# Expert biases spread over 128 partitions, and the engines' queues in another order, in a cross-attention and soft-expert kernel

## The diff under test

The biases lie eight times over in 128 partitions, and `pick` has 128 rows; rows from 48 on are zero in the columns that are used, so the bias product adds the same values. One rounding by ACT takes the place of two. The biases load behind expert 0. The lo part of the second context moves from POOL to DVE, and those of the first context and of Wv from DVE to POOL. The queues of PE, ACT, DVE and POOL and the banks up to the first experts are in another order.

```diff
-    bd_in, bd_hi = own("bd_in", [3 * E, D]), own("bd_hi", [3 * E, D], F32R)
-    bd_parts, pick = own("bd_parts", [3 * E, D], F32R), own("pick", [3 * E, E], F32R)
+    bd_in, bd_parts = own("bd_in", [P, D]), own("bd_parts", [P, D], F32R)
+    pick = own("pick", [P, E], F32R)
...
     TURNS = (
-        ("k", 0, 0, 4), ("k", 0, 1, 5), ("k", 0, 2, 6), ("k", 0, 3, 7), ("k", 1, 2, 6), ("q", 0, 0, 7),
-        ("v", 0, 1, 6), ("q", 0, 1, 7), ("k", 1, 0, 6), ("k", 1, 1, 4), ("v", 0, 0, 6), ("v", 1, 1, 4),
+        ("k", 0, 0, 4), ("k", 0, 1, 5), ("k", 0, 2, 6), ("k", 0, 3, 7), ("k", 1, 0, 5), ("q", 0, 1, 7),
+        ("q", 0, 0, 5), ("k", 1, 3, 7), ("k", 1, 2, 5), ("v", 1, 0, 6), ("v", 0, 1, 7), ("k", 1, 1, 6),
...
# SP
-        sp.dma_start(bd_in[:], bd).then_inc(s_bd_in, 16)
...
         load_expert(0)
+        sp.dma_start(bd_in[:], bd).then_inc(s_bd_in, 16)
...
# PE, down(e)
-            pe.matmul(dst, pick[:, e:e + 1].to_broadcast([3 * E, P]), bd_parts[:], start=True, stop=False)
+            pe.matmul(dst, pick[:, e:e + 1].to_broadcast([P, P]), bd_parts[:], start=True, stop=False)
...
# PE, order
         first_keys(0, 2)
+        first_keys(0, 3)
         first_keys(1, 0)
         first_keys(1, 1)
         first_keys(1, 2)
         transpose_x()
-        first_keys(0, 3)
         first_keys(1, 3)
-        project_k(2)
+        project_k(0)
+        project_q(1)
         project_q(0)
-        project_v(0, 1)
+        project_k(3)
         scores(0, 0)
         scores(0, 1)
-        project_q(1)
-        project_k(0)
+        project_k(2)
+        project_v(1, 0)
+        scores(0, 2)
+        project_v(0, 1)
...
# ACT
-            copy(bd_parts[0:2 * E, :], bd_in[0:2 * E, :]).then_inc(s_bd, 1)
-            copy(bd_hi[2 * E:3 * E, :], bd_in[2 * E:3 * E, :]).then_inc(s_bd_hi, 1)
+            copy(bd_parts[:], bd_in[:]).then_inc(s_bd, 1)
...
         move_keys(0, 1)
-        move_keys(0, 2)
+        weight_hi(WV)
         move_x()
-        weight_hi(WV)
-        move_keys(1, 2)
+        move_keys(1, 0)
         move_queries(0)
-        round_biases()
         exps(0, 0)
         exps(0, 1)
         exps(0, 2)
-        move_values(0, 0)
+        round_biases()
         exps(0, 3)
...
# DVE
-            dve.wait_ge(s_bd_hi, 1)
+            dve.wait_ge(s_bd, 1)
             low = slice(2 * E, 3 * E)
-            lower(bd_parts[low, :], bd_in[low, :], bd_hi[low, :]).then_inc(s_bd, 1)
+            lower(bd_parts[low, :], bd_in[low, :], bd_parts[low, :]).then_inc(s_bd, 1)
             dve.wait_ge(s_ident, 2)
-            dve.tensor_tensor(pick[:], ident[0:3 * E, 0:E], ident[0:3 * E, 2 * E:3 * E], ALU.add).then_inc(s_pick, 1)
+            dve.tensor_tensor(pick[:], ident[:, 0:E], ident[:, 2 * E:3 * E], ALU.add).then_inc(s_pick, 1)
...
         weight_lo(WK)
+        move_keys(0, 0)
         norm_x()
-        context_lo(0)
-        move_keys(0, 0)
+        context_lo(1)
+        move_keys(0, 2)
         move_keys(0, 3)
-        weight_lo(WV)
+        move_queries(1)
...
# POOL
         one_over_std_x()
-        context_lo(1)
+        context_lo(0)
         scale_gain()
+        weight_lo(WV)
         residual_input()
...
# host
-    shared["bd"] = np.concatenate([given["bd"]] * 3)
+    shared["bd"] = np.concatenate([given["bd"]] * (P // E))
```

More of the change, by code:

```diff
@@ L173, in build @@
     s_cmax, s_diag, s_lowered, s_cexp = (pair_of_sems(n) for n in ("col_max_s", "diagonal_s", "logits_lowered", "comb_exp"))
-    s_ones, s_bd_hi, s_bd, s_pick = sem("ones_ready"), sem("bd_rounded"), sem("bd_parts_ready"), sem("pick_ready")
+    s_ones = sem("ones_ready")
+    s_bd, s_pick = sem("bd_parts_ready"), sem("pick_ready")
     s_part, s_tot_t, s_cinv = sem("comb_parts"), sem("comb_total_t"), sem("comb_inv_s")
@@ L504, in down @@
                 need(pe, s_eo[b], e - 1)
+            dst = bank(DOWN_BANKS[e % 2])[:, 0:D]
             if e == 0:
@@ L507, in down @@
                 pe.wait_ge(s_pick, 1)
-            dst = bank(DOWN_BANKS[e % 2])[:, 0:D]
-            pe.matmul(dst, pick[:, e:e + 1].to_broadcast([3 * E, P]), bd_parts[:], start=True, stop=False)
+            pe.matmul(dst, pick[:, e:e + 1].to_broadcast([P, P]), bd_parts[:], start=True, stop=False)
             if e < E - 1:
@@ L550, in _ @@
         transpose_x()
-        first_keys(0, 3)
         first_keys(1, 3)
-        project_k(2)
+        project_k(0)
+        project_q(1)
         project_q(0)
-        project_v(0, 1)
+        project_k(3)
         scores(0, 0)
         scores(0, 1)
-        project_q(1)
-        project_k(0)
+        project_k(2)
+        project_v(1, 0)
+        scores(0, 2)
+        project_v(0, 1)
         project_k(1)
-        scores(0, 2)
-        project_v(0, 0)
         scores(0, 3)
-        project_v(1, 1)
+        project_v(1, 2)
+        transpose_probs(0, 1)
         scores(1, 0)
-        transpose_probs(0, 1)
         transpose_probs(0, 2)
         transpose_probs(0, 0)
-        project_k(3)
         scores(1, 1)
+        project_v(1, 1)
         project_v(0, 2)
-        project_v(1, 2)
+        scores(1, 2)
+        project_v(0, 0)
+        transpose_probs(0, 5)
         transpose_probs(0, 3)
-        scores(1, 2)
-        transpose_probs(0, 5)
         transpose_probs(0, 4)
         scores(1, 3)
+        transpose_embeddings(1)
         attend_values(0, 0)
-        transpose_embeddings(1)
         transpose_probs(1, 1)
+        transpose_probs(1, 0)
         attend_values(0, 1)
-        transpose_probs(1, 0)
+        project_out(0, 0)
         transpose_probs(1, 2)
-        transpose_embeddings(0)
-        project_v(1, 0)
-        project_out(0, 0)
         transpose_probs(1, 4)
-        transpose_probs(1, 5)
         transpose_probs(1, 3)
         project_out(0, 1)
+        transpose_probs(1, 5)
         attend_values(1, 0)
         attend_values(1, 1)
+        transpose_embeddings(0)
         project_out(1, 0)
+        transpose_x2(0)
         project_out(1, 1)
-        transpose_x2(0)
+        transpose_embeddings(3)
         transpose_embeddings(2)
-        transpose_embeddings(3)
         route_logits(0, 0)
@@ L604, in _ @@
         transpose_maxima(0)
-        transpose_dispatch(0, 1)
         spread_rowmax(0)
@@ L609, in _ @@
         transpose_dispatch(1, 0)
-        gather_slots(0, 2)
-        gather_slots(0, 3)
+        transpose_dispatch(0, 1)
         transpose_maxima(1)
@@ L614, in _ @@
         gather_slots(1, 1)
+        spread_rowmax(1)
+        gather_slots(0, 2)
         transpose_dispatch(1, 1)
-        spread_rowmax(1)
+        gather_slots(0, 3)
         project_hidden(0, GATE)
@@ L629, in _ @@
         down(2)
+        combine(0, 0)
         combine(1, 0)
-        combine(0, 0)
         for e in range(4, E):
@@ L780, in _ @@
         exps(0, 2)
-        move_values(0, 0)
+        round_biases()
         exps(0, 3)
         move_probs(0, 1)
-        move_probs(0, 2)
-        move_keys(1, 3)
+        move_probs(0, 0)
         exps(1, 0)
+        move_values(1, 1)
         exps(1, 1)
-        move_probs(0, 3)
-        move_values(1, 2)
+        exps(1, 2)
+        move_values(0, 0)
+        move_probs(0, 4)
         move_probs(0, 5)
-        exps(1, 2)
-        move_attended(0, 0)
         exps(1, 3)
+        move_probs(1, 0)
+        down_hi(0)
         move_attended(0, 1)
+        move_probs(1, 2)
+        move_probs(1, 3)
+        move_probs(1, 5)
         move_embeddings(0)
[L796 to L799, removed]
         move_x2(0)
+        move_embeddings(3)
         move_embeddings(2)
-        move_embeddings(3)
         dispatch_exps(0, 0)
@@ L807, in _ @@
         dispatch_exps(1, 1)
+        move_rowmax(0)
+        move_dispatch(1, 0)
         move_slots(0, 1)
+        move_dispatch(0, 1)
         combine_exps(0, 0)
         down_hi(1)
-        move_slots(0, 2)
+        combine_exps(0, 1)
         down_hi(2)
-        move_slots(1, 1)
-        move_dispatch(1, 1)
-        combine_exps(0, 1)
         combine_exps(1, 0)
@@ L818, in _ @@
         hidden_gate(0)
+        move_slots(1, 3)
         hidden_hi(0)
@@ L1047, in _ @@
         weight_lo(WK)
+        move_keys(0, 0)
         norm_x()
-        context_lo(0)
-        move_keys(0, 0)
+        context_lo(1)
+        move_keys(0, 2)
         move_keys(0, 3)
-        weight_lo(WV)
+        move_queries(1)
         embedding_statistics(0)
         embedding_statistics(2)
-        move_values(0, 1)
[L1056 to L1061, removed]
+        embedding_statistics(4)
+        pair_max(0, 0)
+        embedding_statistics(6)
+        move_keys(1, 2)
+        move_keys(1, 3)
+        pair_inv(0, 0)
+        pair_max(0, 1)
+        move_values(1, 0)
+        pair_max(0, 2)
+        move_values(0, 1)
+        pair_inv(0, 1)
         move_keys(1, 1)
[L1063 to L1066, removed]
         pair_max(0, 3)
         pair_inv(0, 2)
-        move_values(1, 1)
         embedding_variance()
+        pair_max(1, 0)
+        move_probs(0, 2)
+        pair_max(1, 1)
+        move_values(1, 2)
```

(50 more changed lines are left out.)

## The program it belongs to

```python
def xattn(x, context):                      # x has been normalised
    q, k, v = split_heads(x @ Wq), split_heads(context @ Wk), split_heads(context @ Wv)
    attn = softmax(einsum('bhid,bhjd->bhij', q, k) * scale)
    out = einsum('bhij,bhjd->bhid', attn, v)
    return out.transpose(0, 2, 1, 3).reshape(...) @ Wo + bo

def ffn(x):                                 # x has been normalised
    x = layernorm(x, norm_g, norm_b)
    se = layernorm(slot_embeds, slot_g, slot_b) * scale
    logits = einsum('bnd,esd->bnes', x, se)
    dispatch = softmax(logits, axis=1)
    combine = softmax(logits.reshape(B, N, -1), axis=-1)
    slots = einsum('bnd,bnes->besd', x, dispatch)
    gate = gelu(einsum('besd,edf->besf', slots, Wg) + bg)
    up = einsum('besd,edf->besf', slots, Wu) + bu
    eout = einsum('besf,efo->beso', gate * up, Wd) + bd
    return einsum('bns,bso->bno', combine, eout)

x = x + xattn(layernorm(x), ctx)
x = x + ffn(layernorm(x))
```

## The kernel as it stood

| what | value |
| --- | --- |
| time before | 179.07 us, median of 3 runs (178.93 to 181.39) |
| profiled execution | 179.79 us; span of its slowest core (core 1) 178.2 us |
| spans of cores 0 to 7 | 174.8, 178.2, 174.5, 177.7, 176.7, 174.5, 177.8, 174.3 us |
| busy on core 1 | PE 164.1 us (92%), DVE 85.6, ACT 86.3, POOL 66.3 |
| chain that ended last | PE 85%, DMA 7%, ACT 2%, DVE 2% |
| PE's waits in the first 90 us, core 1 | Wk 3.5, ctxT_lo from POOL 2.5, ident 1.9, x2T 1.3, diagonal 0.4, slots 0.3, xn 0.2 us |
| the same, core 7 | Wk 2.6, ident 1.9, x2T 1.3, ctxT_lo from POOL 0.6, diagonal 0.4, slots 0.3 us |
| granted clock, core 1, 10 to 20 us | 0.85 (0.98 from 20 to 30 us, then 0.99 to 1.00) |

### Its profile

How to read it: one execution, slowest core, us unless ns; L and a number is a source line. 1 busy time by engine, 2 the same in 40 slices (tenths; PEclk the granted TensorE clock), 3 DMA queues, 4 the chain that set the end, 5 groups by cost and what they waited for, 6 DMA issues and landing times.

```text
span 178.2 us, 3692 instructions; the slowest of 8 cores (174.3 to 178.2 us)
## 1 busy us (share of the span) xinstructions
PE 164.1 (92%) x1167; PEld 139.6 (78%) x1167; DVE 85.6 (48%) x206; ACT 86.3 (48%) x213; POOL 66.3 (37%) x89
## 2 busy tenths in 40 slices
PE   1594999999999888999999999999999999999992
PEld 1352875766888885487999999999999999999961
DVE  0174387755545548856434254675243432452422
ACT  3036254566542556885542645374355554743310
POOL 1035025588752144670050504533354155234000
PEclk9999799999999999999999999999999999999999
DMA  3999506923617720000186787966776688200001
GB/s 49 264 264 286 170 0 207 408 98 80 279 44 313 248 105 0 6 0 0 30 328 229 234 290 309 295 230 212 325 249 220 258 343 256 97 4 0 0 0 52
DMA packets 4337, 30.22 MB, mean 170 GB/s; under 512 B 496, under 2 KB 1152, under 8 KB 2144
## 3 DMA queue, kind: packets, MB, share of 16 engines
q1 hardware_dynamic: 4032, 29.48, 47.5%
q10 hardware_dynamic: 288, 0.52, 1.1%
HBM read 29.77 MB, written 0.23 MB: 168 GB/s over the span
## 4 chain that ended last, share of the span: by engine, by line
PE 85%; DMA 7%; ACT 2%; DVE 2%; issue 1%; POOL 1%; SPq 0%; DVEq 0%; ACTq 0%; POOLq 0%
PE banks L495 32%; PE banks L312 9%; PE banks L314 7%; PE banks L313 6%; PE banks L478 4%; PE banks L540 4%; DMA x_in<-in_x 4%; PE banks L372 4%; PE banks L450 3%; PE banks L405 3%; DMA ctxT<-in_ctxT 3%; PE banks L418 3%; PE banks L509 3%; PE banks L356 2%; PE banks L429 2%
## 5 line engine op out<-in xcount | busy, mean ns | idle before, releaser
L495 PE MATMUL banks<-slots,weights_raw 128*128 128x128 f32 x512 | 59.8, 275 | 0.3 <-ACT dispatch L648 0.3
L495 PEld LDWEIGHTS banks<-slots,weights_raw 128*128 128x128 f32 x512 | 59.1, 192 | 1.3 <-issue 0.9
L1221 POOL TENSOR_TENSOR down_halves<-weights_raw,down_halves 128x512 fp32r<-128x512 f32 x30 | 37.4, 1270 | 55.3 <-ACT down_halves L648 55.3
L1031 DVE SCALAR_TENSOR_TENSOR hidden<-banks,col_in,gate 128x128 f32<-128x128 f32 x64 | 18.0, 343 | 35.9 <-PE banks L495 35.9
L739 ACT ACTIVATE gate<-banks,col_in 128x128 f32<-128x128 f32 x64 | 18.3, 369 | 13.5 <-PE banks L495 13.3
L648 ACT ACTIVATE hidden_hi<-hidden 128x512 fp32r<-128x512 f32 x15 | 9.5, 631 | 28.4 <-DVE hidden L1031 28.4
L312 PE MATMUL banks<-down_halves,hidden_hi 128*128 128x256 f32 x60 | 18.5, 308 | 0.0
L313 PE MATMUL banks<-down_halves,hidden_hi 128*128 128x256 f32 x60 | 16.9, 282 | 0.0
L314 PE MATMUL banks<-down_halves,hidden_lo 128*128 128x256 f32 x60 | 16.9, 282 | 0.0
L648 ACT ACTIVATE down_halves<-weights_raw 128x1024 fp32r<-128x1024 f32 x15 | 15.7, 1049 | 0.1
L844 DVE TENSOR_TENSOR hidden_lo<-hidden,hidden_hi 128x512 fp32r<-128x512 f32 x15 | 10.3, 690 | 10.6 <-ACT hidden_hi L648 10.6
(11 more groups left out here) (124 smaller groups left out, 240.4 us busy)
## 6 DMA issues: line engine op xcount, KB each, us to landing
weights_raw<-in_experts SPq DMA_DIRECT2D x16, 1536.0 KB, 7.1
se_in<-in_slot_embeds SPq DMA_DIRECT2D x1, 1024.0 KB, 8.4
w_raw<-in_Wk ACTq DMA_DIRECT2D x2, 256.0 KB, 6.0
Wq_s<-in_Wq SPq DMA_DIRECT2D x1, 512.0 KB, 4.5
w_raw<-in_Wv SPq DMA_DIRECT2D x1, 512.0 KB, 5.6
Wo_s<-in_Wo SPq DMA_DIRECT2D x1, 512.0 KB, 7.6
ctxT<-in_ctxT SPq DMA_DIRECT2D x2, 188.0 KB, 5.5
ctxT<-in_ctxT SPq DMA_DIRECT2D x1, 376.0 KB, 5.3
```

The costliest lines, as they stand in the source:

```text
L495: mm = pe.matmul(dst[:, f * R:f * R + R], wraw[:, e % RING, first:first + P], expert_slots(c, e), start=c == 0, stop=c == DC - 1)
L1031: done = dve.scalar_tensor_tensor(out=hid[:, e % 2, f, :], in0=bank(GATE_UP_BANKS[UP])[:, f * R:f * R + R], scalar=bias_of(e, UP, f), in1= ...
L1221: done = pool.tensor_tensor(wd[:, e % DOWN_RING, 1, part], source, raw(wd[:, e % DOWN_RING, 0, part]), ALU.subtract)
```

## On the chip

New time over old: 0.958, so faster.

The changed kernel takes 172.26 us (median of 4 runs, 171.6 to 172.28) against 179.2 us before (178.93 to 181.39): a ratio of 0.958, 95% interval 0.950 to 0.966; the two medians lie 6.9 us apart. Executions that something on the chip disturbed are left out of all comparisons, so some ratios rest on fewer executions than others.

What follows compares the result with a forecast made beforehand. The prediction took PE, busy 92% of the span, to bound the kernel. From 179.1 us it took 2.1 for rows, 0.8 for the wait and 0.4 for the clock, and added 0.4 for order: 176.2 us, range 173.8 to 178.8.

Steps and rivals of the forecast that it cites:

- 0.13 us for the row count: Bias product among expert matmuls: changing from 48 to 128 rows saves 0.13 us each, 2.1 us over 16 experts, all on path.
- the switch from float32 to float32r: First float32r product behind float32 matmuls: the change of type adds 0.16 us, which equal row counts would not remove.
- the shorter wait: Start, late cores: PE waits less for the second context's remainder, made by DVE in 0.93 us, not POOL's 1.77; saves 0.8 us.
- the clock: Start, up to the scores: a shorter PE gap may keep the clock up; counted as 0.4 us saved.
- The charge of 0.4 us for the new order: Engine queues: the new order can give back little and may bring new waits; 0.4 us added to the time.
- The forecast's way to a slower kernel: Scores: ACT stalls 2 us for late biases and 0.13 us isn't from rows; about 180 us, two stalls 183; slower given 0.05.

## Afterwards

### Why the forecast was wrong

**The main cause: a bias product of 48 rows between products of 128 rows costs PE 0.38 us more than one of 128 rows, 16 times.** The time fell from 179.2 to 172.26 us, and the rows of the bias product are most of it. The old kernel with 128 rows in that product, and nothing else of the change, took 0.971 of the old time (interval 0.960 to 0.982), and the part from its first expert to the end 95.4 us instead of 101.7. The new kernel with 48 rows in it took 177.5 us (0.991 of the old time, where the new kernel has 0.958), with 101.6 us for that part. It is all on PE, which waits in this stretch only 0.7 us near the very end. The rows of PE at one expert, before and after (start us, duration us; L495 are the products of the expert, L509 is the bias product, L312 and L313 follow it):

```profile
99.28 3.73 PE L495 MATMUL banks<-slots,weights_raw 128*128 128x128 f32 x32
102.94 0.38 PE L509 MATMUL banks<-bd_parts,pick 48*128 48x256 f32 x1
103.25 0.39 PE L312 MATMUL banks<-down_halves,hidden_hi 128*128 128x256 f32 x1
103.47 0.28 PE L313 MATMUL banks<-down_halves,hidden_hi 128*128 128x256 f32 x1
```

```profile
96.16 3.73 PE L495 MATMUL banks<-slots,weights_raw 128*128 128x128 f32 x32
99.65 0.36 PE L509 MATMUL banks<-bd_parts,pick 128*128 128x256 f32 x1
99.85 0.28 PE L312 MATMUL banks<-down_halves,hidden_hi 128*128 128x256 f32 x1
99.97 0.28 PE L313 MATMUL banks<-down_halves,hidden_hi 128*128 128x256 f32 x1
```

From the start of the group to L313 it is 4.19 us before and 3.81 after: 0.38 us, and 16 x 0.38 = 6.1 us.

**What the product's rows do.** With 64 rows the new kernel took 177.81 us and with 80 rows 171.67. So it isn't the rows left out that cost but the step between 64 and 80. In the timelines of 48 and 64 rows the weight loads of the bias product and of the product behind it start together with their matmuls; with 80 and 128 rows the load behind starts 0.12 us ahead of its matmul, hidden under the one before. The Trainium skill (TensorEngine Tiling (Array Packing), Key Properties) says that "Changing tiling mode (not just tile) drains the TensorE", and under Performance Considerations it names row tiling for contractions of up to 64. The runs agree with that rule if a product of 64 rows or fewer counts as another mode than its neighbours: the switch there and the switch back then show as 0.38 us together. That it is such a mode is an inference and not shown; the traces show the added time and the step.

**The term that failed: 0.13 us for the row count, 2.1 us over 16 experts.** The forecast was 176.2 us. It named the row count as the cause and had its direction right, but the term measured 0.38 us, 6.1 in all. The trace of the kernel before holds all of it. 32 expert matmuls take (3.73 - 0.275) / 31 = 0.111 us each, 0.275 being the mean duration of one, so the bias product was due 3.57 us after the group and came at 3.66; it then took 0.31 us and the next 0.22, where the steady distance is 0.12. That is 0.09 + 0.19 + 0.10 = 0.38 us. Two readings made 0.13 of it.

First, only the distances behind the start of the bias product were counted, 0.31 + 0.22 us. The 0.09 us that PE lost ahead of it was not looked at.

Second, 0.16 us of the rest was charged to the switch from float32 to float32r, because a three-part product (a sum of three float32r products) behind the queries showed 0.33 us for its first matmul and 0.17 for its second (0.13 + 0.09 + 0.16 = 0.38). The row ahead of those in the same trace shows what that was:

```profile
23.97 1.78 PE L356 MATMUL banks<-xT,Wq_s 128*128 128x224 f32 x8
```

Eight matmuls end 1.78 us after their start, and one of them lasts 0.353 us, so they start (1.78 - 0.353) / 7 = 0.20 us apart, and the next would be due at 23.97 + 8 x 0.204 = 25.60 us. The record of the first float32r matmul says 25.43, or 0.17 us early, and the second is recorded at 25.76, where 25.60 + 0.17 = 25.77 is due. So no cost of the switch shows; the recorded start of the first matmul is early. The new kernel says the same: 3.57 us of expert matmuls and one bias product at 0.12 make 3.69 us, and the product behind starts 99.85 - 96.16 = 3.69 us after the group, while the bias product's own start is recorded 0.08 us early (3.49 instead of 3.57). That is why its recorded starts put 0.17 us of the gain ahead of the bias product and 0.11 at it.

**The start, forecast at 0.8 us for the shorter wait and 0.4 for the clock, less 0.4 for the new order.** Direction and place were right, and the sum of the three, 0.8 us, was small as well. Without the rows the change is worth 1% (0.991 of the old time, interval 0.987 to 0.994, when the new kernel has 48 rows), 1.7 us of 179.2. Two things make it up. PE reached the first three-part product, the first that needs the remainder (lo part) of the second context, 11.7 to 13.3 us after the start of the span before and 11.1 to 11.7 after, with the wait for the key weights Wk taken off, core by core; that is 1.1 us less on average. On the two slowest cores themselves it is only 16.79 against 16.65 us, as Wk came 1.9 us later after. And the clock: before, on the three slowest cores, the stretch from that product to the first scores took 5.7 to 5.8 us instead of the 4.1 of the others, with the granted clock at 0.62 from 16 to 20 us on the slowest:

```profile
12.00:16.00 4.00, 2.11 (x9) 1.03 (x8) 2.18 (x5) 2.34 (x5) 1.37 (x1) 1.00 1.01 313
16.00:20.00 4.00, 3.21 (x10) 3.13 (x11) 2.20 (x4) 1.10 (x2) 0.90 (x3) 0.62 0.96 294
```

These are the stretch, its length, the busy us of PE, PEld, DVE, ACT and POOL, then the clock (the numbers in brackets count instructions, the last two are DMA's busy share and GB/s). PE was busy 2.11 of the 4 us ahead of the fall; then the clock was at the lower level of 1.2 GHz for part of the stretch. The same stretches after:

```profile
12.00:16.00 4.00, 3.82 (x14) 2.10 (x13) 1.79 (x4) 1.46 (x3) 2.15 (x2) 1.00 0.98 271
16.00:20.00 4.00, 4.00 (x22) 3.56 (x21) 1.73 (x4) 1.72 (x3) 2.89 (x3) 1.00 0.96 316
```

PE was busy 3.82 us and the clock stayed at 2.4 GHz, and no core of this execution lost the 1.6 us to the clock. With the second context's remainder put back on POOL and the first context's on DVE, all else of the change kept, PE waited 1.5 to 2.3 us for it on every core, two cores lost 1.6 us to the clock again, and the time was 173.8 us. That supports the forecast's reading of the wait, though the intervals of the two times (0.953 to 0.969 and 0.950 to 0.966 of the old time) don't hold them apart. The count of cores does: a mean clock of 0.990 or less is seen on 32 of 128 cores in the kernel before, among them the slowest core of 14 in 16 executions, on 7 of 32 with the remainder back on POOL, and on 2 of 112 with it on DVE in the new kernel and its versions with fewer rows.

**The charge of 0.4 us for the new order.** It made the wait for the diagonal longer (0.4 to 1.2 us). On the slowest core it lost nothing in sum: from the first three-part product to the first expert it is 58.0 us after, on four of the eight cores, and 58.2 to 58.3 before on the cores whose clock held. The other four take 58.9 to 59.3 us after: PE waits there 0.6 to 1.0 us for xT, moved by ACT. None of them was the slowest in this execution.

**The forecast's way to a slower kernel did not come.** It was a stall of 2 us in the scores while ACT waits for the biases, which now load behind expert 0, with the 0.13 us a matter of the operand and not of rows: about 180 us, and 183 with two stalls (by its own terms 182.3). ACT was idle 1.1 us for the biases, and no engine's wait of note followed from it. The operand is ruled out as well: with 48 and 64 rows of the same operand the cost is there, with 80 it is not.

**The sum.** With 6.1 us for the rows, where 2.1 was forecast, 1.7 for start, clock and order together, where 0.8 was forecast, 179.2 - 6.1 - 1.7 = 171.4, against 172.26 measured. The 0.9 us left over is within what the intervals of the two ratios allow and is not explained further.

### What to carry to other kernels

Where a matmul with few contraction rows stands between full ones, pad it with zero rows past 64: here 80 rows were as good as 128 and saved 0.38 us per occurrence, while 64 rows saved nothing. Counts between 64 and 80 were not tried. To price a matmul at a switch, compare from a point well ahead of it to a point well behind it with the steady spacing of the groups on either side; the distances between single starts at the switch are shifted by up to 0.17 us, and one sees either too little or a cost that isn't there. And at a start that waits for inputs, look at which engine makes the operand that PE wants first: in the new order PE waited for it 1.5 us or more on every core with POOL (1.77 us for the subtraction), and 0 to 2.0 us with DVE (0.93 us), at most 1 us on 27 of 32 cores.

### What the runs showed of the hardware

- A float32r product of 48 or 64 rows by 256 columns between products of 128 rows costs 0.38 us more than one of 80 or 128 rows. Against the steady distances it is 0.09 ahead of it, 0.19 at it and 0.10 behind it. Its modelled duration hardly shows it (0.38 against 0.36 us).
- The change from float32 to float32r operands costs PE nothing that the rows show, though the start of the first float32r matmul is recorded 0.08 to 0.17 us early.
- A wait of PE of 2.5 us early in the kernel, with 2.11 us busy out of 4, was followed by a stretch at a granted clock of 0.62 in the kernel before; it cost 1.6 us. The wait alone doesn't decide it: at 1.8 us the clock fell on one core and held on two, and in the new kernel with the second context's remainder back on POOL it fell at 2.0 and 2.2 us and held on a core that waited 2.3.
